# Convolution kernel with a wavelet branch: the order of image 0's low halves, of two residuals and of one copy, and two results moved to GpSimd

## The chip, the cores and the metric

The kernel runs on one core of a Trainium2 chip. The metric is device time in microseconds (us) of one execution, as the median of the runs. Engines: TensorE (PE) does matmuls, VectorE (DVE), ScalarE (ACT) and GpSimd (POOL) do elementwise work, SyncE (SP) issues most of the DMAs and ScalarE the rest.

## The reference, cut to what matters

The input `x` has 4 images of 32 channels, 96 x 96. Two branches are added to it, one after the other:

```python
x = x + L0(gn(x), sigma_x, sigma_y, opacity)   # splat: a sum over 48 x 48 patches with Gaussian kernels, clipped to 0..1
x = x + L1(gn(x), dw_w, dw_b, pw_w, pw_b, cv_w, cv_b)

def L1(x, ...):
    ll, ch, cv, cd = haar_dwt(x)                # four 48 x 48 subbands of each channel: 128 channels
    t = stack of the transposed subbands        # [4, 128, 48, 48]
    t = conv2d(t, dw_w, groups=128, pad=1) + dw_b     # depthwise 3 x 3
    t = conv2d(t, pw_w, 1 x 1) + pw_b
    t = conv2d(t, cv_w, 3 x 3, pad=1) + cv_b
    t = gelu(t)
    return haar_idwt(the four subbands of t, transposed back)
```

`gn` takes one mean and one variance for each image and channel (32 groups of one channel). `haar_dwt` forms sums and differences of neighbouring rows and columns, `haar_idwt` undoes it the same way. Everything is float32 outside of the matmuls.

## The kernel before, in words

**Layout.** In the first branch a tile is one column half of a pair of images: tile 0 and 1 are the left and right halves of images 0 and 1, tile 2 and 3 those of images 2 and 3; the 128 partitions hold 2 images x 2 row halves x 32 channels. In the second branch the 128 partitions are the subband channels of one image, and the work goes image by image, b = 0 to 3.

**First branch.** TensorE turns the pixels and sums them against the kernels (`splat`, line 861), ScalarE clips at zero from PSUM into `r_sb` (`clip_low`, line 663, five groups of rows for each tile), and VectorE takes the minimum with 1 and adds to `x_sb` (`residual(t, i)`, line 1021, in two row parts of 960 and 1344 columns). Each residual raises `x1_done`. Behind both parts of a tile come its row and column sums, which make the subbands in `hp` (`row_sums` and `column_sums`, lines 365 to 378): for tiles 2 and 3 on GpSimd (`sums`, line 542), which waits for `x1_done`. ScalarE squares the result for the variance (`squares`, line 674).

**Between the branches.** SyncE copies subbands from `hp` to `ht` (`subbands(t)`, line 432, four DMAs of 288 KB for each tile, behind `cols_done`), and the sums for the mean and variance to the partitions that need them (`moments(q)`, line 420, four small DMAs for each pair of images). VectorE works out the scale (`image_moments`, line 1091), and GpSimd (left half) and ScalarE (right half) normalise into the padded image `tpad` (`normalise_subbands`, lines 560 and 690).

**Second branch, for image b.** ScalarE begins the depthwise sum with tap 0 and the bias (`tap0`, line 700); VectorE adds the eight other taps (`depthwise`, `last_tap`, lines 1105 to 1122, the last one in six row groups). The sum of image 0 lies in SBUF (`acc0`), those of images 1 to 3 in PSUM banks 2 to 7. Each row group is then split into two float16 halves for TensorE: ScalarE writes the high half (`depth_hi`, line 716), VectorE subtracts it from the sum and writes the low half (`depth_lo`, line 1124). TensorE convolves in five row groups (`convolve`, line 922) into banks 0 and 1 in turn; the pointwise convolution is folded into its weights. ScalarE applies GELU (`gelu`, line 726) and issues the DMA that spreads the activations back over all partitions (`gelu_back`, `yp_in`).

**Result.** GpSimd makes the first sums of images 0 to 2 (`first_sums`, line 573), in `k1`. VectorE does the rest (`result(b)`, line 1138): the second sums of images 2 and 3, two column additions into `k2` (L1156), and two additions of half of `k2` to the residual in `r_sb` (L1164). It raises `res_done`; SyncE stores the image (`store`, line 466) and loads the residual of image b + 2 into the same half of `r_sb` (`residual_in`, line 443), which waits for that store. The lower half of image 3 goes another way: three inverse matmuls on TensorE (L966), `low_result` on VectorE (line 1168) and stores on ScalarE's and SyncE's queues.

**Order.** Every engine's list is written out by hand, and an engine takes its instructions strictly in that order; a `wait_ge` holds all that stands behind it. The lists that the change touches: VectorE from `depthwise(0)` on (lines 1241 to 1263), ScalarE from the clips of tile 3 on (lines 796 to 803), GpSimd from `first_sums` on (line 614), SyncE from `subbands(0)` on (lines 492 to 500), and TensorE's wait ahead of the first convolution (line 956), which asks for all 20 clips (`relu_done`).

## Time and profile before

| What | Value |
|---|---|
| median of 3 runs | 258.3 us (256.62 to 259.56) |
| profiled execution | 257.98 us, its span 256.2 us |
| TensorE busy | 206.8 us, 81% of the span |
| VectorE busy | 210.7 us, 82% |
| ScalarE busy | 108.6 us, 42% |
| GpSimd busy | 88.5 us, 35% |

The span runs from the first instruction to the last; the executions' own times are the device's and stand a little above it. All times inside the profile count from the span's start. A busy share is an average over stages that have different limits, and idle time of an engine costs something only where another waits for it. Lines such as L1128 are lines of the kernel before. An instruction on VectorE or GpSimd that is held by something inside the engine counts as busy, so it shows as a long instruction and not as a wait.

### The profile page before, as it was taken

How to read it: one execution, taken by the hardware profiler on the slowest of the kernel's cores; microseconds unless marked ns; L12 is line 12 of the kernel's file. 1: busy time of each engine (PE TensorE's matmuls, PEld its weight loads, DVE VectorE, ACT ScalarE, POOL GpSimd, SP SyncE). 2: the span in 40 equal slices, each digit the busy share in tenths (PEclk: the TensorE clock that was granted, in tenths of full speed). 3: DMA queues.
4: the chain of work that ended last, by engine and by line, in shares of the span. 5: the costliest groups of instructions: out<-in, count | busy, mean ns of one | idle time of the engine just before them, and what ended most of it. 6: DMA issues, size and time to landing. Idle time of an engine off the chain costs nothing.

```text
span 256.2 us, 3452 instructions
## 1 busy us (share of the span) xinstructions
PE 206.8 (81%) x1349; PEld 128.1 (50%) x1349; DVE 210.7 (82%) x264; ACT 108.6 (42%) x179; POOL 88.5 (35%) x70
## 2 busy tenths in 40 slices
PE   1003899799999999991993994999999999999920
PEld 1002678478878888780441442444454445444500
DVE  2599878994699659999999776799889999993842
ACT  2516897314886293315069513832173125111100
POOL 0847999915500340005949121460000700210000
PEclk9999999999999999997698899799999999999995
DMA  7999300000050720000000499988322221869697
GB/s 190 226 229 188 101 3 0 0 9 4 4 188 12 135 54 0 3 0 1 0 0 3 62 197 235 232 201 127 69 47 49 46 46 38 140 180 210 184 240 209
DMA packets 12996, 24.73 MB, mean 97 GB/s; under 512 B 6690, under 2 KB 7732, under 8 KB 11828
## 3 DMA queue, kind: packets, MB, share of 16 engines
q1 hardware_dynamic: 9716, 19.58, 34.4%
q10 hardware_dynamic: 3264, 4.93, 8.6%
q8 instruction: 10, 0.16, 0.4%
q14 instruction: 6, 0.05, 0.1%
HBM read 6.16 MB, written 4.72 MB: 42 GB/s over the span
## 4 chain that ended last, share of the span: by engine, by line
DVE 39%; PE 21%; DMA 10%; ACT 10%; POOL 8%; SPq 7%; issue 3%; ACTq 1%; DVEq 0%; POOLq 0%
PE psum L936 16%; DVE psum L1107 9%; DVE acc L1107 9%; POOL kt L539 7%; DVE xt_u L1128 6%; DMA out_dram<-r_sb 4%; PE psum L879 3%; ACT cst L686 3%; DMA x_sb<-in_x_dram 3%; SPq L470 2%; SPq L454 2%; DMA ht<-hp 2%; DVE x_sb L1029 2%; DVE small L984 1%; DVE r_sb L1164 1%
## 5 line engine op out<-in xcount | busy, mean ns | idle before, releaser
L936 PE MATMUL psum<-xt_u,cv_t 128*128 128x470 f16 (+5 forms) x540 | 112.5, 367 | 13.2 <-DVE xt_u L1128 9.2
L936 PEld LDWEIGHTS psum<-xt_u,cv_t 128*128 128x128 f16 x540 | 52.1, 100 | 64.2 <-issue 15.0
L879 PE MATMUL psum<-kt,xt_u 128*128 128x280 f16 (+14 forms) x648 | 75.6, 274 | 1.9 <-POOL kt L539 1.8
L1107 DVE SCALAR_TENSOR_TENSOR psum<-xh_t,dwc,psum 128x2304 f32<-128x2304 f32 (+2 forms) x45 | 66.3, 1499 | 2.3 <-ACT psum L713 1.5
L879 PEld LDWEIGHTS psum<-kt,xt_u 128*128 128x128 f16 x648 | 59.1, 99 | 16.4 <-POOL kt L539 2.6
L733 ACT ACTIVATE kt<-psum,small 128x480 f32<-128x480 f32 (+1 forms) x20 | 14.7, 734 | 61.3 <-PE psum L936 61.3
L1107 DVE SCALAR_TENSOR_TENSOR acc<-xh_t,dwc,acc 128x2304 f32<-128x2304 f32 (+2 forms) x15 | 22.4, 1533 | 4.2 <-ACT acc L713 4.0
L671 ACT ACTIVATE r_sb<-psum,small 128x480 f32<-128x480 f32 (+1 forms) x20 | 12.0, 638 | 28.1 <-PE psum L879 28.1
L582 POOL TENSOR_TENSOR hp<-kt 128x1152 f32<-128x1152 f32 x3 | 7.9, 2636 | 46.4 <-DMA kt<-kt 46.4
L857 PE MATMUL psum<-cst,xh_t 128*128 128x128 f32 x72 | 13.3, 314 | 4.8 <-POOL xh_t L532 3.5
L1164 DVE SCALAR_TENSOR_TENSOR r_sb<-ht,r_sb 128x1152 f32<-128x1152 f32 (+1 forms) x8 | 9.3, 1206 | 8.4 <-DMA r_sb<-x_sb 8.3
L1029 DVE SCALAR_TENSOR_TENSOR x_sb<-r_sb,x_sb 128x960 f32<-128x960 f32 (+1 forms) x8 | 11.8, 1478 | 5.0 <-ACT r_sb L671 5.0
L1018 DVE TENSOR_TENSOR xt_u<-psum,xt_u 128x512 f16<-128x512 f32 (+1 forms) x20 | 12.3, 633 | 4.0 <-ACT xt_u L651 3.8
L369 POOL TENSOR_TENSOR r_sb<-x_sb 128x1152 f32<-128x1152 f32 x2 | 5.5, 2758 | 28.8 <-DVE x_sb L1029 28.8
L539 POOL TENSOR_TENSOR kt<-hp,kt 128x812 f16<-128x812 f32 (+8 forms) x10 | 14.7, 1496 | 0.0
L686 ACT ACTIVATE cst<-x_sb,small 128x480 f32<-128x480 f32 (+1 forms) x20 | 13.5, 677 | 2.2 <-DVE x_sb L1029 1.5
L539 POOL TENSOR_TENSOR kt<-ht,kt 128x728 f16<-128x728 f32 (+6 forms) x8 | 13.5, 1720 | 0.3 <-ACT kt L643 0.2
L713 ACT ACTIVATE psum<-xh_t,dwc 128x768 f32<-128x768 f32 x9 | 8.5, 984 | 10.8 <-DVE small L1089 10.7
L857 PEld LDWEIGHTS psum<-cst,xh_t 128*128 128x128 f32 x72 | 9.3, 160 | 6.8 <-POOL xh_t L532 3.6
L651 ACT ACTIVATE xt_u<-psum 128x512 f16<-128x512 f32 (+1 forms) x20 | 10.9, 550 | 3.9 <-PE psum L857 3.8
L724 ACT ACTIVATE xt_u<-psum 128x384 f16<-128x384 f32 x18 | 8.4, 491 | 9.5 <-DVE psum L1107 8.1
L1128 DVE TENSOR_TENSOR xt_u<-psum,xt_u 128x384 f16<-128x384 f32 x18 | 9.4, 550 | 3.3 <-ACT xt_u L724 3.3
(126 smaller groups left out, 205.4 us busy)
## 6 DMA issues: line engine op xcount, KB each, us to landing
ht<-hp SPq DMA_DIRECT2D x16, 288.0 KB, 5.9
kt<-kt ACTq DMA_DIRECT2D x12, 288.0 KB, 4.5
r_sb<-x_sb SPq DMA_DIRECT2D x12, 288.0 KB, 6.3
out_dram<-r_sb SPq DMA_DIRECT2D x12, 288.0 KB, 4.8
x_sb<-in_x_dram SPq DMA_DIRECT2D x8, 288.0 KB, 7.7
x_sb<-in_x_dram SPq DMA_DIRECT2D x4, 576.0 KB, 16.3
cvw<-in_L_conv_cv_w_dram SPq DMA_DIRECT2D x1, 576.0 KB, 19.0
x_sb<-x_sb SPq DMA_DIRECT2D x2, 288.0 KB, 5.0
```

The source lines that it names most:

```text
L539: pool.tensor_tensor(kt[:, 1, KOFF[n]:KOFF[n + 1]], slot(n), kt[:, 0, KOFF[n]:KOFF[n + 1]], ALU.subtract).then_inc(kt_lo_done, 1)
L671: act.activation(r_sb[:, t % 2, r0 * PATCH:r1 * PATCH], bank_splat[g][:, 0:n], ACT.Relu, scale=espl).then_inc(relu_done, 1)
L686: act.activation(waste[:, 0:(r1 - r0) * PATCH].rearrange("p (h w) -> p h w", w=PATCH), x_pix(q)[:, r0:r1, nbc * PATCH:(nbc + 1) * PATCH], ...
L733: act.activation(y[b % 2][:, r0 * PATCH:r1 * PATCH], bank_out[n % 2][:, 0:(r1 - r0) * PATCH], ACT.Gelu, bias=gbias, scale=cscale).then_inc ...
L857: last = pe.transpose(bank_tr[TR_BANK[at]][:, P * s:P * (s + 1)], xh[t % 2][:, j, RB * a:RB * (a + 1), :], ident)
L879: last = pe.matmul(o[:, lo - r0:hi - r0, c0:c1], xt[:, xs, t % 2, n, :], src[:, lo - ROWS[a][0]:hi - ROWS[a][0], :], start=(first and (xs, ...
L936: last = pe.matmul(o[:, h0 - r0:h1 - r0, c0:c1], cv_t[:, ws, t, :], u[:, b % 2, us, h0 + dr:h1 + dr, c0 + dc:c1 + dc], start=(t == TAP_ORD ...
L1018: dve.tensor_tensor(lo, bank_tr[TR_BANK[TB * t + m]][:, 0:len(ch) * P], hi, ALU.subtract).then_inc(xt_lo_done, 1)
L1029: dve.scalar_tensor_tensor(xv, r, 1.0, xv, ALU.min, ALU.add, accum_out=mom[:, at:at + 1]).then_inc(x1_done, 1)
L1107: return dve.scalar_tensor_tensor(rows, tap_in(b, t)[:, g0:g1], tap_w(t), rows, ALU.mult, ALU.add)
L1128: dve.tensor_tensor(rows[:, 1], depth(b)[:, g], rows[:, 0], ALU.subtract).then_inc(u_lo_done, 1)
L1164: ins = dve.scalar_tensor_tensor(xv, k2b[:, dc].rearrange("p (h w) -> p h w", w=PATCH), 0.5, xv, ALU.mult, ALU.add)
```

## The change

Five edits. VectorE's list does `depth_lo(0, g)` and the GELU bias right behind image 0's last taps, and `residual(2, 1)` behind them, just ahead of tile 3's residuals. ScalarE's list puts image 0's high halves ahead of the last two clips of tile 3, and the first GELU between tile 2's squares; TensorE's first convolution waits for 18 clips instead of 20. SyncE's list puts `subbands(2)` ahead of `moments(1)`. Results 0 and 1 leave VectorE for GpSimd, each behind its `first_sums`; there the factor 0.5 is an instruction of its own, on `k2` in place, and the two additions to `r_sb` follow. VectorE keeps results 2 and 3 as `last_sums`, which starts its own subtraction only when `res_done` has reached b - 1.

```diff
--- before.py
+++ after.py
@@ -303,6 +303,7 @@
         LO_AFTER = {5: [(0, 0), (0, 1), (0, 2)], 6: [(0, 3)], 7: [(0, 4)],
                     12: [(1, 0)], 13: [(1, 1)], 14: [(1, 2)], 16: [(1, 3)], 17: [(1, 4)]}
         RIGHT_AFTER = 6
+        POOL_RESULTS = 2
         LOWER_TURN = NJ * HALF // RB // 4
 
         def quarter(b):
@@ -376,6 +377,16 @@
             ev, od = rs[:, :, :, 0:PATCH:2], rs[:, :, :, 1:PATCH:2]
             eng.tensor_tensor(dst[:, 0:2], ev, od, ALU.add)
             return eng.tensor_tensor(dst[:, 2:4], ev, od, ALU.subtract)
+
+        def columns_back(eng, b):
+
+            kb = piece(k1[b % 2], b)
+            k2b = k2[:, 0:4 * quarter(b) * PATCH].rearrange("p (x n) -> p x n", x=2)
+            for dc, op in enumerate((ALU.add, ALU.subtract)):
+                ins = eng.tensor_tensor(k2b[:, dc].rearrange("p (h r w) -> p r h w", r=2, w=PATCH),
+                                        kb[:, 0:4:2].rearrange("p r (h w) -> p r h w", w=PATCH),
+                                        kb[:, 1:4:2].rearrange("p r (h w) -> p r h w", w=PATCH), op)
+            return ins
 
         def hp_tile(t):
 
@@ -492,8 +503,8 @@
             subbands(0)
             moments(0)
             subbands(1)
+            subbands(2)
             moments(1)
-            subbands(2)
             subbands(3)
             residual_in(0)
             residual_in(1)
@@ -583,6 +594,23 @@
                 if b < B - 2:
                     ins = pool.tensor_tensor(kb[:, 2:4], yb[:, 0:4:2], yb[:, 1:4:2], ALU.subtract)
                 ins.then_inc(k1_done, 1)
+
+            def result(b):
+
+                pool.wait_ge(k1_done, b + 1)
+                if b == 0:
+                    pool.wait_ge(tpad_left, B)
+                    pool.wait_ge(tpad_right, B)
+                else:
+                    pool.wait_ge(res_done, b)
+                link(columns_back(pool, b))
+                link(pool.tensor_scalar(k2, k2, 0.5, None, ALU.mult))
+                pool.wait_ge(x1_in[b], 64)
+                for dc in range(2):
+                    xv = r_sb[:, b % 2, :].rearrange("p (h w) -> p h w", w=W)[:, :, dc:W:2]
+                    k2b = k2[:, SUB * dc:SUB * (dc + 1)].rearrange("p (h w) -> p h w", w=PATCH)
+                    ins = pool.tensor_tensor(xv, k2b, xv, ALU.add)
+                ins.then_inc(res_done, 1)
 
 
             pool.wait_ge(const_in, 16)
@@ -611,9 +639,10 @@
             subband_scale(1)
             normalise_subbands(2)
             normalise_subbands(3)
-            first_sums(0)
-            for b in range(1, B - 1):
+            for b in range(POOL_RESULTS):
                 first_sums(b)
+                result(b)
+            first_sums(2)
 
 
         @block.scalar
@@ -793,13 +822,15 @@
                     act.activation(edge_w[0:KE, :], bank_edge, ACT.Copy)
                 act.activation(cv_t[:, 0, taps[0]:taps[-1] + 1, :].rearrange("p t o -> p (t o)"),
                                bank_tr[m][:, 0:len(taps) * P], ACT.Copy).then_inc(w_hi_done, 1)
-            for g in range(1, NG):
-                clip_low(3, g)
+            clip_low(3, 1)
+            clip_low(3, 2)
             depth_hi(0)
+            clip_low(3, 3)
+            clip_low(3, 4)
             tap0(1)
             squares(2, 0)
+            gelu_back(0, range(1))
             squares(2, 1)
-            gelu_back(0, range(1))
             squares(3, 0)
             squares(3, 1)
             gelu_back(0, range(1, NG))
@@ -953,7 +984,7 @@
             pe.wait_ge(edge_ready, 1)
             pe.matmul(bank_all, edge_w[0:KE, :], edge[0:KE, ALL:ALL + 1], start=True, stop=True,
                       skip_group_check=True).then_inc(all_done, 1)
-            pe.wait_ge(relu_done, TILES * NG)
+            pe.wait_ge(relu_done, TILES * NG - 2)
             for b in range(B):
                 convolve(b)
 
@@ -1135,29 +1166,22 @@
                     if g >= 2:
                         depth_lo(b, g - 2)
 
-            def result(b):
+            def last_sums(b):
 
                 kb = piece(k1[b % 2], b)
-                if b >= B - 2:
-                    dve.wait_ge(yp_in[b], 64)
-                    yb = piece(yp[b % 2], b)
-                    if b == B - 1:
-                        dve.tensor_tensor(kb[:, 0:2], yb[:, 0:4:2], yb[:, 1:4:2], ALU.add)
-                    link(dve.tensor_tensor(kb[:, 2:4], yb[:, 0:4:2], yb[:, 1:4:2], ALU.subtract))
+                dve.wait_ge(yp_in[b], 64)
+                dve.wait_ge(res_done, b - 1)
+                yb = piece(yp[b % 2], b)
+                if b == B - 1:
+                    dve.tensor_tensor(kb[:, 0:2], yb[:, 0:4:2], yb[:, 1:4:2], ALU.add)
+                link(dve.tensor_tensor(kb[:, 2:4], yb[:, 0:4:2], yb[:, 1:4:2], ALU.subtract))
                 if b < B - 1:
                     dve.wait_ge(k1_done, b + 1)
-                if b == 0:
-                    dve.wait_ge(tpad_left, B)
-                    dve.wait_ge(tpad_right, B)
-                else:
-                    dve.wait_ge(res_done, b)
-                k2b = k2[:, 0:4 * quarter(b) * PATCH].rearrange("p (x n) -> p x n", x=2)
-                for dc, op in enumerate((ALU.add, ALU.subtract)):
-                    ins = dve.tensor_tensor(k2b[:, dc].rearrange("p (h r w) -> p r h w", r=2, w=PATCH),
-                                            kb[:, 0:4:2].rearrange("p r (h w) -> p r h w", w=PATCH),
-                                            kb[:, 1:4:2].rearrange("p r (h w) -> p r h w", w=PATCH), op)
+                dve.wait_ge(res_done, b)
+                ins = columns_back(dve, b)
                 link(ins)
                 dve.wait_ge(x1_in[b], 64)
+                k2b = k2[:, 0:4 * quarter(b) * PATCH].rearrange("p (x n) -> p x n", x=2)
                 xr = r_sb[:, b % 2, 0:4 * quarter(b) * PATCH].rearrange("p (h w) -> p h w", w=W)
                 for dc in range(2):
                     xv = xr[:, :, dc:W:2]
@@ -1242,10 +1266,10 @@
             weights_lo()
             for g in range(ND):
                 last_tap(0, g)
-            residual(2, 1)
             for g in range(ND):
                 depth_lo(0, g)
             gelu_bias()
+            residual(2, 1)
             residual(3, 0)
             residual(3, 1)
             depthwise(1, 1, 6)
@@ -1256,9 +1280,8 @@
             finish_depth(2)
             depthwise(3)
             finish_depth(3)
-            result(0)
-            for b in range(1, B):
-                result(b)
+            for b in range(POOL_RESULTS, B):
+                last_sums(b)
             for step, rows in enumerate(LOW):
                 low_result(step, *rows)
```

## Rows read from the trace of the kernel before

**Rows 1.** Chain of waits, 112 to 162: start, length (us), what.

```profile
116.79 1.48 DVE x_sb L1029 x2
118.27 11.49 DVE xt_u L1128 x6
...
156.70 0.68 ACT kt L733
...
160.13 1.38 PE psum L936 x3
```

**Rows 2.** Views of lines 1128 and 1156: ns min/median/max of one, first and last start.

```profile
L1128 DVE TENSOR_TENSOR xt_u<-psum,xt_u x18: 546/550/558, 158.5 to 215.3; 128x384 f16<-128x384 f32 x18
L1128 DVE TENSOR_TENSOR xt_u<-acc,xt_u x6: 546/2456/2978, 118.2 to 129.2; 128x384 f16<-128x384 f32 x6
...
L1156 DVE TENSOR_TENSOR ht<-hp x8: 753/1350/3773, 215.7 to 242.2; 128x1152 f32<-128x1152 f32 x6, 128x576 f32<-128x576 f32 x2
```

**Rows 3.** Stretches: busy us of PE, PEld, DVE, ACT, POOL (instructions); clock, DMA share, GB/s.

```profile
118.30:128.90 10.60, 7.12 (x28) 3.05 (x29) 10.60 (x5) 0.96 (x3) 10.44 (x4) 0.68 0.00 1
132.50:142.10 9.60, 5.62 (x23) 2.12 (x22) 9.49 (x6) 9.17 (x22) 9.41 (x4) 0.86 0.01 2
123.30:126.50 3.20, 3.20 (x12) 1.41 (x12) 3.20 (x2) 0.00 (x0) 3.12 (x3) 0.61 0.00 0
160.10:163.00 2.90, 2.87 (x9) 0.99 (x10) 2.88 (x6) 1.90 (x4) 0.54 (x1) 0.50 1.05 260
216.00:243.20 27.20, 27.20 (x144) 13.44 (x142) 21.96 (x17) 3.68 (x5) 2.64 (x1) 1.00 0.79 176
```

**Rows 4.** Timeline of GpSimd: start, length (us), idle before it and who ended that.

```profile
159.29 1.35 POOL L566 TENSOR_SCALAR xh_t<-ht,small 128x1152 f32<-128x1152 f32 x1 [7.88 <-issue]
...
197.95 2.63 POOL L582 TENSOR_TENSOR hp<-kt 128x1152 f32<-128x1152 f32 x1 [27.23 <-DMA kt<-kt]
...
222.32 2.64 POOL L582 TENSOR_TENSOR hp<-kt 128x1152 f32<-128x1152 f32 x1 [19.15 <-DMA kt<-kt]
```

**Rows 5.** Timeline of VectorE, images 1 to 3.

```profile
132.36 13.49 DVE L1107 SCALAR_TENSOR_TENSOR psum<-xh_t,dwc,psum 128x768 f32<-128x768 f32 x7
148.48 0.19 DVE L1097 TENSOR_TENSOR small<-small 128x30 f32<-128x30 f32 x1 [2.62 <-DMA small<-small]
...
149.65 6.98 DVE L1107 SCALAR_TENSOR_TENSOR psum<-xh_t,dwc,psum 128x2304 f32<-128x2304 f32 x5
158.53 0.56 DVE L1128 TENSOR_TENSOR xt_u<-psum,xt_u 128x384 f16<-128x384 f32 x1 [1.90 <-ACT xt_u L724]
...
190.94 20.53 DVE L1107 SCALAR_TENSOR_TENSOR psum<-xh_t,dwc,psum 128x768 f32<-128x768 f32 x12
```

**Rows 6.** Timeline of TensorE, its last work.

```profile
243.00 2.10 PE L966 MATMUL psum<-kt,x_sb 128*128 128x288 f32 x6
```

**Rows 7.** Timeline of VectorE, the tail.

```profile
237.51 2.63 DVE L1164 SCALAR_TENSOR_TENSOR r_sb<-ht,r_sb 128x1152 f32<-128x1152 f32 x2 [4.75 <-DMA r_sb<-x_sb]
...
247.89 3.43 DVE L1175 TENSOR_TENSOR x_sb<-psum,x_sb 64x288 f32<-64x288 f32 x6
```

**Rows 8.** Timeline of ScalarE.

```profile
116.68 2.58 ACT L724 ACTIVATE xt_u<-acc 128x384 f16<-128x384 f32 x6
130.00 2.83 ACT L713 ACTIVATE psum<-xh_t,dwc 128x768 f32<-128x768 f32 x3 [10.74 <-DVE small L1089]
...
233.03 0.75 ACT L733 ACTIVATE kt<-psum,small 128x480 f32<-128x480 f32 x1 [4.95 <-PE psum L936]
```

**Rows 9.** Timeline of SyncE's queue: DMA issues.

```profile
83.69 4.81 SPq L441 DMA_DIRECT2D ht<-hp  x4
142.85 2.50 SPq L428 DMA_DIRECT2D small<-small  x4
145.45 12.01 SPq L441 DMA_DIRECT2D ht<-hp  x8
```

**Rows 10.** The page's DMA issues: count, KB each, median us to landing.

```profile
kt<-kt ACTq DMA_DIRECT2D x4, 144.0 KB, 4.6
```

## The prediction

> **What bounds the kernel now.** I read the chain of waits first, then the timelines of VectorE and GpSimd side by side, then single stretches. The chain [rows 1] shows what holds up image 0's convolution: after its last taps VectorE does one residual of tile 2 (1.48 us), and then the six low halves of image 0 take 11.49 us. Such a subtraction costs 0.55 us where the depthwise sum lies in PSUM, and has a median of 2.46 us for image 0, whose sum lies in SBUF [rows 2]. The residual just ahead of them is what starts GpSimd on tile 2's row and column sums, and from 118.3 to 128.9 both engines are busy without a break, GpSimd with 4 instructions, VectorE with 5 [rows 3]: a VectorE instruction with both operands in SBUF gets its turn only between two of GpSimd's. The same is seen at the end: L1156 costs 1.35 us, and once 3.77 [rows 2], beside GpSimd's L582 at 222.32 [rows 4]. A VectorE instruction with one operand in PSUM is not held: in 132.5 to 142.1 GpSimd is busy for 9.41 us and VectorE, on image 1's taps, for 9.49 of 9.60 [rows 3].
>
> Behind that stands VectorE's own work. Image 1's taps start at 132.36, stop for 2.62 us at the DMA that brings the moments of tiles 2 and 3, go on at 149.65, and stop for 1.90 us at ScalarE's high halves [rows 5]; ScalarE was still held by image 0, whose last GELU begins at 156.70, and TensorE starts image 1 at 160.13 [rows 1]. From then on it hardly rests (the last image's 27.20 us are all busy [rows 3]), so its end, 243.1, is the start of image 1 plus 83. The tail is not TensorE's: the inverse matmuls end at 245.1 [rows 6], but VectorE, which makes all four results, waits 4.75 us for image 2's residual, then for image 3's, and begins the 3.43 us of low results only at 247.89 [rows 7]. Stores end the span at 256.2.
>
> **Part 1: image 0's low halves first.** The last taps end at 116.8. ScalarE makes the six high halves beside them from 116.68 on, in 2.58 us [rows 8], and VectorE follows at 0.5 us each, as GpSimd is idle: they end near 119.8, where they now end near 129.8. Two clips of tile 3 go behind the high halves; the lowered count of `relu_done` lets TensorE's first groups go without them. TensorE starts image 0 near 118 and needs the 27 us of the last image, plus some 2 for a low clock: it ends near 147, not 156.7. ScalarE's bias part of image 1, which waited 10.74 us and took 2.83 from 130.0 on [rows 8], comes at 120 to 123. Then come ten squares and the first GELU with its table load, whose order among themselves changes too: all but the last square took 9.2 us of ScalarE [rows 3], so they end near 133, ahead of what waits for them below.
>
> **Part 2: residuals later.** Tile 2's second residual ends at 121.4 (1.48). Tile 3's two follow with both operands in SBUF, so they meet the sums that GpSimd has just been released to do. The first has 960 columns where the other has 1344, so 1.1 us, and slips in as GpSimd starts; the second waits out one GpSimd instruction (2.64) and takes 1.5: 126.7. If both are held, 129.4. Image 1's taps so start at 126.7, not 132.36; the first seven instructions (13.49 us [rows 5]) end at 140.2. GpSimd's sums of tile 2 need 9.4 us alone [rows 3] plus the 2.6 that VectorE puts in between: they end at 133.5, later than now; tile 3's end at 143, about as now.
>
> **Part 3: tile 2's subbands ahead of the moments.** SyncE waits for 133.5, issues four subband copies and then the four moments. Four such issues took 4.81 us at 83.69 and 6.0 (half of 12.01) from 145.45 on; the moments were in 5.63 us after their first issue (142.85 to 148.48 [rows 5, 9]). I take 4.8, as the queues are empty at 133: 133.5 + 4.8 + 5.6 = 143.9. VectorE is ready at 140.2 and waits 3.7 us: the step that is moved ahead costs it that, as the moments alone would be in by 139. The ends are 140.8, where the moments' issues end, and 146.6, with copies at 1.5 us each and 1.5 for traffic. What the step gives is tile 2's copies 12 us earlier, so the left half of image 2, which GpSimd normalises at 159.29 [rows 4], is no longer close to its due time.
>
> The Trainium skill ("DMA: Bandwidth & Descriptors", Queues, rings and completion order) says that each ring takes up its descriptors in order, which speaks against this step: the moments would stand behind 1.1 MB of subbands. By it the sum would move toward the late case of the first rival. No small copy stands behind large ones in this trace, so it can't be checked here.
>
> **Sum to the start of image 1.** The moments are in 4.6 us earlier (148.48 to 143.9), and ScalarE's stop of 1.90 goes, since image 0 ends at 147 and the high halves are due at 151: 160.1 - 6.5 = 153.6. TensorE has then stood still for 6.5 us and comes back at a low clock. After 3.4 us of rest it was granted 0.50 in 160.1 to 163.0, after the 5.8 ahead of image 0 still 0.61 in 123.3 to 126.5 [rows 3], so a longer rest leaves it low for longer; I add 0.8. VectorE's images 2 and 3 move by 6.5 with their waits in place. TensorE ends 5.7 earlier, at 237.4.
>
> **Part 4: results 0 and 1 on GpSimd.** Each is two additions of 1152 columns (2.64), a scaling of 2304 in place (L566 has 1.35 for 1152, so 2.7), and two more additions: 13.3 us [rows 4]. Bounds: 12.1, with the 2.35 that the four sums have on average [rows 3] for each addition, and twice 13.3, as no row has GpSimd write every second column of `r_sb`; the middle goes by the nearest row, the same sums of the same size. Result 0 starts near 163, when ScalarE has normalised image 3. Result 1 follows the first sums of image 1 (now from 197.95 on, then from some 191.5, 5.3 long) and ends at 210. Image 2's last sums need it only at 222.3 - 5.7 + 2.6 + 1.4 = 220.6, GpSimd's and VectorE's sums being done one after the other there, so there are 10 us in hand; beyond them residual 3, behind store 1, would slip too. All else on GpSimd's queue behind them is the first sums of image 2. VectorE loses both results from its end, and the loads of residuals 2 and 3 are over before they are used, so the stops of [rows 7] go.
>
> **The tail.** Image 3's activations: the GELU of 233.03 (0.75 [rows 8]), an issue of 0.6 and 4.6 to land [rows 10] make 239.0, less 5.7 is 233.3. Six VectorE instructions at 0.75 (half of 1.35 and the fixed part) end at 237.8, when the first inverse is ready. Six low results at 0.57 end at 241.2, now 251.3. The stores took 4.9 behind the last one; image 3's own store no longer stands just ahead of them on SyncE's queue, so 4.5. Span 245.7. The profiled run took 257.98 for its span of 256.2, so 1.8 more: **247.5 us**. It stands 0.1% under the median of 258.3, which I let be: -4.2%.
>
> **Rivals.** (1) The moments come late. At 146.6 image 1 starts only 3.8 earlier and the run takes 250.2; SyncE waits for GpSimd, and GpSimd for its turn with VectorE. Against it are the empty queues at 133. Chance 0.18. Early ones (140.8) would give 244.4: 0.10.
> (2) The front gains and the tail doesn't, because residual 3, the stores or image 3's activations keep the end where it is behind TensorE: 258.0 - 5.7 = 252.3. Against it: the loads wait for result 0, which ends at 177, not 221. Chance 0.08.
> (3) Slower: GpSimd's results take VectorE's turns from the taps of images 2 and 3. They add 26.6 us of GpSimd time, all beside those taps. If each held the taps as the sums held the low halves, the run would take 247.5 + 26.6 = 274; it is slower than before by over 1% from 13.4 of the 26.6 on. Against it are the taps beside GpSimd in [rows 3], and 20.53 us of taps at 190.94 with the two additions of 197.95 inside [rows 4, 5]; 13.49 for its first seven instructions leaves 7.0 for two whole taps and three short ones, the 6.98 that the same five took at 149.65, away from any of GpSimd's additions. Chance 0.03. The Trainium skill ("Perfetto Trace Analysis", Optimizing Scalar/DVE Operations) warns that moving work between these two engines might not help, as they share a read port; these rows speak against it for operands in PSUM.
> (4) Little comes of it: image 1 is held where it is by something that no row shows, and the tail alone yields 2 us: 256. Chance 0.05.
>
> **Numbers.** The forecast has 0.56, (1) 0.28 on its two sides, (2) 0.08, (4) 0.05, (3) 0.03. About 1% is what a measurement of this kernel can tell from no change. Faster by over 1%: 0.92; within 1%: 0.05; slower: 0.03. The range of 8 in 10 takes in the early moments with a smaller loss of clock, the late ones and (2): 243.5 to 252.3.
>
> **What would show it.** In the new trace: image 0's low halves at 0.5 us each, over before 120.5; tile 3's second residual at about 4 us; VectorE waiting 1 to 6 us for the moments; no stop before image 1's low halves; image 1 on TensorE at 153 to 155; GpSimd's results 13 us each, with the twelve tap instructions of an image still at 20.5; low results right behind the inverse matmuls. I am wrong if taps stretch beside GpSimd, if result 1 ends after 220, or if image 1 starts after 157.

## The result and the profile after

The changed kernel takes 249.84 us (median of 4 runs, 249.52 to 250.0) against 258.93 (median of 4, 256.62 to 260.24): a ratio of 0.9657, 95% interval 0.9583 to 0.973. The forecast was 247.5, inside a range of 243.5 to 252.3. The profiled execution took 249.52 us for a span of 247.7, so the gain there is 8.5 us of span. In three of the kernels further below one run of four was a slow one (results_on_vector 257.51, only_results_moved 254.97, which is the profiled one, scaling_forms 244.07 us): their medians hold it, their ratios don't. In the changed kernel's line numbers the low halves are L1159, residuals L1060, taps L1138, GpSimd's results L386, L607 and L612, the moments' copies L439, the subbands' L452, the convolution L967, VectorE's own second sums of image 2 L1177 and the low results L1199.

VectorE's timeline of the changed kernel (start, length in us, and in brackets the idle time before it and who ended it) answers to [rows 5, 7]:

```profile
117.01 2.89 DVE L1159 TENSOR_TENSOR xt_u<-acc,xt_u 128x384 f16<-128x384 f32 x6
...
122.50 3.98 DVE L1060 SCALAR_TENSOR_TENSOR x_sb<-r_sb,x_sb 128x1344 f32<-128x1344 f32 x1
...
126.42 13.50 DVE L1138 SCALAR_TENSOR_TENSOR psum<-xh_t,dwc,psum 128x768 f32<-128x768 f32 x7
147.30 0.19 DVE L1128 TENSOR_TENSOR small<-small 128x30 f32<-128x30 f32 x1 [7.39 <-DMA small<-small]
...
148.47 6.98 DVE L1138 SCALAR_TENSOR_TENSOR psum<-xh_t,dwc,psum 128x2304 f32<-128x2304 f32 x5
155.36 0.55 DVE L1159 TENSOR_TENSOR xt_u<-psum,xt_u 128x384 f16<-128x384 f32 x1
...
161.34 20.53 DVE L1138 SCALAR_TENSOR_TENSOR psum<-xh_t,dwc,psum 128x768 f32<-128x768 f32 x12 [1.54 <-ACT psum L742]
...
225.55 2.62 DVE L386 TENSOR_TENSOR ht<-hp 128x1152 f32<-128x1152 f32 x2 [2.57 <-POOL hp L593]
...
241.48 3.43 DVE L1199 TENSOR_TENSOR x_sb<-psum,x_sb 64x288 f32<-64x288 f32 x6 [2.13 <-PE psum L997]
```

Image 0's six low halves now take 2.89 us instead of 11.49 [rows 1]. The held instruction is tile 3's second residual: 3.98 us. The taps of image 1 start 5.9 us earlier than before. Then VectorE stands for 7.39 us at the moments, where it stood for 2.62; they come at 147.30, only 1.2 us earlier. The stop before image 1's low halves is gone, the one before image 2's taps is as it was, and the twelve taps take 20.53 us beside GpSimd's results as without them [rows 5].

GpSimd's timeline, with the two sums of tile 2 that VectorE cuts into, result 0 and the end of result 1 [rows 4]:

```profile
121.58 3.48 POOL L370 TENSOR_TENSOR r_sb<-x_sb 128x1152 f32<-128x1152 f32 x1 [28.07 <-DVE x_sb L1060]
125.03 3.95 POOL L371 TENSOR_TENSOR r_sb<-x_sb 128x1152 f32<-128x1152 f32 x1
...
167.35 5.24 POOL L386 TENSOR_TENSOR ht<-hp 128x1152 f32<-128x1152 f32 x2 [2.24 <-ACT xh_t L727]
172.69 6.07 POOL L607 TENSOR_SCALAR ht<-ht 128x2304 f32<-128x2304 f32 x1
178.84 5.31 POOL L612 TENSOR_TENSOR r_sb<-ht,r_sb 128x1152 f32<-128x1152 f32 x2
199.75 2.63 POOL L593 TENSOR_TENSOR hp<-kt 128x1152 f32<-128x1152 f32 x1 [15.60 <-DMA kt<-kt]
...
216.47 5.30 POOL L612 TENSOR_TENSOR r_sb<-ht,r_sb 128x1152 f32<-128x1152 f32 x2
```

A result is two pairs of additions at 2.64 and a scaling of 6.07 us, 16.8 in all.

SyncE's queue in the changed kernel [rows 9]:

```profile
133.26 5.64 SPq L452 DMA_DIRECT2D ht<-hp  x4
139.01 4.64 SPq L439 DMA_DIRECT2D small<-small  x4
...
190.84 4.56 SPq L465 DMA_DIRECT2D r_sb<-x_sb  x4
...
242.43 2.83 SPq L363 DMA_DIRECT2D out_dram<-x_sb  x3
```

ScalarE's timeline: its last GELU of image 0, and the issue of its last copy of image 1's activations:

```profile
145.50 0.67 ACT L762 ACTIVATE kt<-psum,small 128x384 f32<-128x384 f32 x1 [3.72 <-PE psum L967]
...
191.15 0.56 ACTq L776 DMA_DIRECT2D kt<-kt  x1
```

TensorE's timeline at the start of images 0 and 1 and at the inverse matmuls [rows 6]:

```profile
118.17 0.77 PE L967 MATMUL psum<-xt_u,cv_t 128*128 128x480 f16 x3 [1.73 <-DVE xt_u L1159]
...
156.96 1.38 PE L967 MATMUL psum<-xt_u,cv_t 128*128 128x480 f16 x3 [11.49 <-DVE xt_u L1159]
...
240.79 2.10 PE L997 MATMUL psum<-kt,x_sb 128*128 128x288 f32 x6
```

TensorE starts image 0 at 118.17 instead of 121.78, ends it at 145.5, and rests for 11.49 us for VectorE. Image 1 starts 3.2 us earlier than before, and the inverse matmuls only 2.2 (240.79 against 243.00). The stretches behind the long rest (columns as in [rows 3]) show where the last microsecond goes:

```profile
157.00:160.00 3.00, 3.00 (x10) 1.08 (x11) 2.81 (x6) 2.04 (x3) 1.41 (x2) 0.50 0.95 215
160.00:164.00 4.00, 4.00 (x17) 1.77 (x16) 2.66 (x3) 3.06 (x4) 4.00 (x2) 0.73 0.80 175
```

The granted clock is 0.50 (1.2 GHz) to 160, as it was behind the rest of 3.4 us [rows 3], but still 0.73 on average over the next 4 us. Image 1's first group takes 8.19 us to its GELU at 165.15, against 7.23 before (160.13 to 167.36).

From the start of the inverse matmuls to the end of the span it is 6.9 us, against 13.2. So of 8.5 us, 2.2 come from the front and 6.3 from the tail.

### The profile page after: what moved, and what is told of

Same layout as the page of the kernel before. It is cut to its first block, busy times and chain, and to the rows that moved or that the text cites. A ratio compares the mean times of both kernels' runs of the same rounds, so it can differ in the third digit from the quotient of the medians.

```text
span 247.7 us, 3456 instructions
## 1 busy us (share of the span) xinstructions
PE 204.6 (83%) x1349; PEld 127.9 (52%) x1349; DVE 194.2 (78%) x256; ACT 108.9 (44%) x179; POOL 123.6 (50%) x80
## 4 chain that ended last, share of the span: by engine, by line
PE 44%; DVE 13%; issue 13%; POOL 12%; SPq 7%; DMA 6%; ACT 4%; DVEq 0%; POOLq 0%
PE psum L967 33%; PE psum L910 8%; POOL kt L550 7%; SPq L452 3%; DVE psum L1138 3%; DMA x_sb<-in_x_dram 3%; SPq L439 3%; DMA ht<-hp 2%; DMA small<-small 2%; POOL r_sb L371 2%; DVE small L1015 2%; POOL r_sb L370 1%; PE psum L888 1%; ACT kt L672 1%; DVE x_sb L1199 1%
## 5 line engine op out<-in xcount | busy, mean ns | idle before, releaser
L967 PE MATMUL psum<-xt_u,cv_t 128*128 128x470 f16 (+5 forms) x540 | 110.0, 362 | 13.2 <-DVE xt_u L1159 13.2
L967 PEld LDWEIGHTS psum<-xt_u,cv_t 128*128 128x128 f16 x540 | 51.7, 99 | 62.6 <-DVE xt_u L1159 11.8
L1138 DVE SCALAR_TENSOR_TENSOR psum<-xh_t,dwc,psum 128x2304 f32<-128x2304 f32 (+2 forms) x45 | 66.3, 1498 | 2.3 <-ACT psum L742 1.5
L1138 DVE SCALAR_TENSOR_TENSOR acc<-xh_t,dwc,acc 128x2304 f32<-128x2304 f32 (+2 forms) x15 | 22.4, 1528 | 4.1 <-ACT acc L742 3.9
L370 POOL TENSOR_TENSOR r_sb<-x_sb 128x1152 f32<-128x1152 f32 x2 | 6.1, 3062 | 28.1 <-DVE x_sb L1060 28.1
L1060 DVE SCALAR_TENSOR_TENSOR x_sb<-r_sb,x_sb 128x960 f32<-128x960 f32 (+1 forms) x8 | 14.0, 1771 | 5.0 <-ACT r_sb L700 4.9
L888 PE MATMUL psum<-cst,xh_t 128*128 128x128 f32 x72 | 13.3, 313 | 4.5 <-POOL xh_t L543 3.5
L593 POOL TENSOR_TENSOR hp<-kt 128x1152 f32<-128x1152 f32 x3 | 9.0, 2996 | 15.6 <-DMA kt<-kt 15.6
L565 POOL TENSOR_TENSOR small<-small,cst 128x2 f32<-128x2 f32 x2 | 1.4, 722 | 24.7 <-DVE small L1134 24.7
L607 POOL TENSOR_SCALAR ht<-ht 128x2304 f32<-128x2304 f32 x2 | 12.1, 6048 | 0.2
L386 POOL TENSOR_TENSOR ht<-hp 128x1152 f32<-128x1152 f32 x4 | 10.5, 2643 | 2.3 <-ACT xh_t L727 2.2
```

The costliest lines, as they stand in the source:

```text
L607: link(pool.tensor_scalar(k2, k2, 0.5, None, ALU.mult))
L888: last = pe.transpose(bank_tr[TR_BANK[at]][:, P * s:P * (s + 1)], xh[t % 2][:, j, RB * a:RB * (a + 1), :], ident)
L967: last = pe.matmul(o[:, h0 - r0:h1 - r0, c0:c1], cv_t[:, ws, t, :], u[:, b % 2, us, h0 + dr:h1 + dr, c0 + dc:c1 + dc], start=(t == TAP_ORD ...
L1060: dve.scalar_tensor_tensor(xv, r, 1.0, xv, ALU.min, ALU.add, accum_out=mom[:, at:at + 1]).then_inc(x1_done, 1)
L1138: return dve.scalar_tensor_tensor(rows, tap_in(b, t)[:, g0:g1], tap_w(t), rows, ALU.mult, ALU.add)
```

## The experiments

Ratios are against the kernel before, which ran beside each. "Inverse" is the start of the inverse matmuls in the profiled execution, "tail" what follows to the end of the span. The starts are good to about 1.5 us: TensorE begins image 0 between 118.2 and 119.7 in the nine profiles whose low halves come early, though no edit touches what lies ahead of it.

| Kernel | Time, us | Ratio, 95% interval | Inverse | Tail |
|---|---|---|---|---|
| before | 258.93 | 1 | 243.0 | 13.2 |
| changed | 249.84 | 0.966 (0.958 to 0.973) | 240.8 | 6.9 |
| results_on_vector | 255.73 | 0.981 (0.973 to 0.990) | 241.1 | 13.2 |
| only_results_moved | 253.97 | 0.974 (0.964 to 0.984) | 246.2 | 6.9 |
| moments_first | 244.71 | 0.942 (0.936 to 0.949) | 235.9 | 6.9 |
| moments_used_later | 244.20 | 0.942 (0.934 to 0.950) | 235.6 | 7.0 |
| moments_first_residual_first | 251.76 | 0.971 (0.966 to 0.976) | 243.0 | 7.0 |
| gpsimd_released_later | 244.32 | 0.944 (0.938 to 0.949) | 235.4 | 7.2 |
| all_three | 242.37 | 0.936 (0.930 to 0.942) | 236.2 | 6.9 |
| scaling_forms | 242.48 | 0.932 (0.924 to 0.941) | 231.6 | 6.9 |
| fast_scaling_only | 249.18 | 0.960 (0.952 to 0.967) | 240.5 | 6.9 |
| high_halves_before_gelu | 239.47 | 0.924 (0.918 to 0.929) | 230.9 | 7.1 |

**moments_first: what makes the moments late?**

```diff
             subbands(1)
+            moments(1)
             subbands(2)
-            moments(1)
             subbands(3)
```

> The changed kernel with moments(1) ahead of subbands(2) again on SyncE; all else as changed. Theory (the four subband issues and the copies queued ahead make the moments late): the squares end at 133.1, so the moments are issued at 133.1 to 135.6 and in by 139; VectorE, ready at 139.9, waits under 1 us instead of 7.4; image 1 starts on TensorE near 149.8 instead of 157.0 and the run takes 242 to 244 us. Rival (the moments are late because of what they wait for, or of traffic that is there anyway): they land at 144 or later, image 1 starts at 154 or later, 247 us or more. A second rival: image 2's subbands become late in their place, VectorE stops longer than 1.5 us before image 2's taps, and the gain is half.

244.71 us, 5.1 less than the changed kernel. The view of the moments' line, for the changed kernel and then for this one (ns min/median/max of an issue; us from issue to landing):

```profile
L439 SPq DMA_DIRECT2D small<-small x4: 605/1016/1872, 139.0 to 143.0; - x4
...
DMA to landing us min/median/max: 3.7/4.5/5.7
```

```profile
L439 SPq DMA_DIRECT2D small<-small x4: 544/605/612, 133.5 to 135.4; - x4
...
DMA to landing us min/median/max: 1.8/2.7/4.1
```

Behind the subbands an issue takes up to 1.87 us instead of 0.61, and a landing 4.5 instead of 2.7; the copies' own issues add 5.6. In VectorE's timeline the wait is gone:

```profile
126.98 13.49 DVE L1138 SCALAR_TENSOR_TENSOR psum<-xh_t,dwc,psum 128x768 f32<-128x768 f32 x7
140.51 0.70 DVE L1128 TENSOR_TENSOR small<-small 128x30 f32<-128x30 f32 x1
...
141.52 1.72 DVE L1131 SCALAR_TENSOR_TENSOR small<-small 128x2 f32<-128x2 f32 x1
...
143.75 6.98 DVE L1138 SCALAR_TENSOR_TENSOR psum<-xh_t,dwc,psum 128x2304 f32<-128x2304 f32 x5
```

The release at 133 is the same in both, so the lateness is the copies', and what they wait for costs nothing. The gain is 5 and not 7.4 us because two of the moments' small instructions, of 0.2 us each with both operands in SBUF, take 0.70 and 1.72 beside GpSimd's sums, which now run at that time. Image 1 starts at 152.2, not 149.8. VectorE's stop before image 2's taps stays at 1.53, so the second rival falls: sending tile 2's subbands ahead bought nothing.

**moments_used_later: who waits behind the wait?** SyncE's order as changed.

```diff
-            depthwise(1, 1, 6)
+            depthwise(1)
             image_moments(1)
-            depthwise(1, 6)
```

> The changed kernel with VectorE's image_moments(1) behind taps 6 and 7 of image 1 instead of ahead of them; SyncE's order as changed. Theory (the wait costs what is queued behind it on VectorE): the two taps fill 5.3 of the 7.4 us, VectorE waits 2.1 us at 145.2, image 1 starts near 151.7 on TensorE; image 2's left half is then normalised at 155 and VectorE's stop before image 2 grows from 1.5 to 3 us: 245 to 247 us. Rival (image 2 needs the scale as early as it has it): the stop before image 2 takes back all 5 us, 249 to 250 us.

244.20 us, as little as with the moments first; 245 to 247 had been expected. In VectorE's timeline image 1's taps run through, and the moments' arithmetic behind them costs its 1.2 us, as GpSimd has ended its sums by then:

```profile
127.39 18.81 DVE L1138 SCALAR_TENSOR_TENSOR psum<-xh_t,dwc,psum 128x768 f32<-128x768 f32 x9
...
149.87 0.56 DVE L1159 TENSOR_TENSOR xt_u<-psum,xt_u 128x384 f16<-128x384 f32 x1 [0.81 <-ACT xt_u L753]
...
155.85 20.53 DVE L1138 SCALAR_TENSOR_TENSOR psum<-xh_t,dwc,psum 128x768 f32<-128x768 f32 x12 [1.53 <-ACT psum L742]
```

So the cost of the late moments was that two taps of image 1 stood behind a wait they do not need; the scale is wanted only by image 2. The expectation took the loss too high in two places: VectorE no longer waits for the moments at all, where 2.1 us had been expected, and image 2's taps start at 155.85 with the usual stop of 1.5, not 3.

**results_on_vector and only_results_moved: what is each half worth?** The first puts `result(0)` and `result(1)` of the kernel before back into VectorE's list of the changed kernel; the second is the kernel before with only these moved:

```diff
+            for b in range(POOL_RESULTS):      # GpSimd
+                first_sums(b)
+                result(b)
+            first_sums(2)
...
-            result(0)                          # VectorE
-            for b in range(1, B):
-                result(b)
+            for b in range(POOL_RESULTS, B):
+                last_sums(b)
```

> The changed kernel with results 0 and 1 back on VectorE; all else as changed. Theory (the tail is bound by VectorE's results and the store and load behind result 0): TensorE ends as in the changed kernel (241), but 40.4 us pass from the end of VectorE's last low half (213.6) to the end of the span, as in the kernel before: span 254, time 255.8 us. Rival (the tail followed TensorE's end anyway): 250 to 251 us.

> The kernel before with results 0 and 1 on GpSimd and no other part of the change. Theory: TensorE ends at 243.1 as before, and the tail behind it is the changed kernel's 6.7 us: span 249.9, time 251.7 us, so most of the change's gain of 9 comes from this part. Rival (the two parts need each other): result 1 ends at about 223 on GpSimd, the load of residual 3 slips, 254 us or more. Rival (GpSimd's results slow VectorE's taps): the twelve tap instructions of images 2 and 3 take over 21 us.

255.73 and 253.97 us. The tail is 13.2 us wherever VectorE makes results 0 and 1, and 6.9 to 7.2 wherever GpSimd makes them, whatever the front does. VectorE's timeline of results_on_vector shows why, as [rows 7] did: both waits are for residuals that are loaded behind store 0 and store 1.

```profile
235.55 2.63 DVE L1177 SCALAR_TENSOR_TENSOR r_sb<-ht,r_sb 128x1152 f32<-128x1152 f32 x2 [4.72 <-DMA r_sb<-x_sb]
...
244.74 1.43 DVE L1177 SCALAR_TENSOR_TENSOR r_sb<-ht,r_sb 128x576 f32<-128x576 f32 x2 [3.76 <-DMA r_sb<-x_sb]
```

The span of results_on_vector is the 254 that was forecast (254.3). For only_results_moved 251.7 was forecast, with TensorE ending as before; by its ratio it is 252.1 on the 258.9 of the kernel before. In its profiled execution the inverse matmuls start at 246.2, 3.2 us later than before: 1.7 of them are there when image 1 starts (161.86 against 160.13), and 1.4 come from the clock behind it (the 27 matmuls after image 1's first three take 7.73 us against 6.30). The tail is 6.9 us all the same, so the rival in which residual 3 slips falls although its 254 is near the median, and the twelve taps take 20.53 us, so the rival with slower taps falls too. By the ratios the results alone are worth 2.6%, the rest alone 1.9% and both 3.4%; the intervals are too wide to say whether they add up.

**moments_first_residual_first: what are the early low halves worth?** On moments_first:

```diff
+            residual(2, 1)
             for g in range(ND):
                 depth_lo(0, g)
             gelu_bias()
-            residual(2, 1)
```

> The kernel with moments(1) ahead of subbands(2) (run moments_first, 244.7 us), and in VectorE's list residual(2, 1) ahead of image 0's low halves again, as in the kernel before. Theory (GpSimd's sums hold VectorE's low halves, and with the moments early nothing covers it): the six low halves take 11.5 us again, image 1's taps start at 132.9 instead of 127.0, no wait for the moments, image 1 starts near 156 on TensorE instead of 152.2, 248 us. Rival (the low halves' place is hidden, the ends are set elsewhere): 244 to 245 us.

251.76 us, 7.1 worse, where 3 were expected. VectorE's timeline:

```profile
118.70 11.57 DVE L1159 TENSOR_TENSOR xt_u<-acc,xt_u 128x384 f16<-128x384 f32 x6
...
149.72 0.19 DVE L1128 TENSOR_TENSOR small<-small 128x30 f32<-128x30 f32 x1 [3.36 <-DMA small<-small]
```

The low halves take 11.57 us again. The second line I had not expected: ScalarE's bias part of image 1 waits for the GELU bias, which stands behind the held halves on VectorE, and all squares stand behind it on ScalarE; so SyncE can send the moments only at 143.34, not 133.54. The low halves' place sets the moments' time too.

**gpsimd_released_later: does the held residual cost?** On moments_first:

```diff
-                pool.wait_ge(x1_done, 2 * (t + 1))
+                pool.wait_ge(x1_done, 2 * TILES)
```

> The kernel with moments(1) ahead of subbands(2), and GpSimd's sums of tiles 2 and 3 wait for all four residuals of their pair (x1_done of 8), so that none of VectorE's residuals runs beside them. Theory: tile 3's second residual falls from 4.0 to 1.55 us, image 1's taps start 2.4 us earlier, GpSimd starts 2.5 us later but ends its first sums at the same time, as nothing cuts in. VectorE gets to image_moments at 138.1, where it may wait 0 to 1 us and its small instructions, with both operands in SBUF, are held beside GpSimd as they were in moments_first (3.2 us instead of 1.2): image 1 starts near 150, 242 to 243 us. Rival (GpSimd's later start moves image 2's subbands and VectorE stops longer ahead of image 2's taps): 244.5 us or more.

244.32 us, no gain. The residual falls to 1.55 us as expected. But VectorE, earlier at the moments, waits 1.12 us for them, and GpSimd's sums, moved later, hold two of the moments' small instructions, as VectorE's timeline shows:

```profile
123.09 1.55 DVE L1060 SCALAR_TENSOR_TENSOR x_sb<-r_sb,x_sb 128x1344 f32<-128x1344 f32 x1
...
139.75 1.84 DVE L1131 SCALAR_TENSOR_TENSOR small<-small 128x2 f32<-128x2 f32 x1
141.63 2.03 DVE L1132 TENSOR_TENSOR small<-small 128x2 f32<-128x2 f32 x1
```

Image 1 starts at 152.45, against 152.23 with the moments first. What VectorE does at the time, not whether GpSimd works, decides what is lost. The rival expected a longer stop ahead of image 2's taps; it is 1.53 us as in the others.

**all_three, scaling_forms: the three together.**

> Moments first on SyncE, GpSimd released after all four residuals, and image_moments(1) behind taps 6 and 7. Theory (each removes its own stop): taps of image 1 run from 124.6 to 143.4, the moments' arithmetic takes 1.2 us as GpSimd has ended its sums or 2 to 3 if not, image 1 starts at 148 to 149 on TensorE, which has then rested 2 to 3 us: 241 us. Rival (image 2 is next: its subbands arrive at 150 whatever VectorE does, and ScalarE's bias part comes behind them): VectorE's stop ahead of image 2's taps grows to 3 us or more, 242.5 to 244 us.

> As all_three, with another form of GpSimd's scaling of k2, which took 6.05 us for 2304 elements where the normalising instruction took 1.35 for 1152: result 0 scales with two immediates (times 0.5, plus 0), result 1 with a scalar from a tile (times -0.5, and the additions subtract). Theory (an immediate scalar or a single operation takes a slower way than the normalising form with two scalars from tiles): one of the two falls to 2.7 us. Rival (in place, or this size, is what is slow): both stay at 6. The whole time is that of all_three within 0.5%, since result 1 is not on the path that sets the end.

242.37 and 242.48 us. Image 1 starts at 152.0 in all_three, not at 148 to 149, and neither theory named the reason: VectorE stops for 3.17 us at ScalarE's high halves, as ScalarE waits for TensorE's last group of image 0. Its timelines of VectorE and TensorE:

```profile
150.39 0.56 DVE L1159 TENSOR_TENSOR xt_u<-psum,xt_u 128x384 f16<-128x384 f32 x1 [3.17 <-ACT xt_u L753]
```

```profile
120.55 7.01 PE L967 MATMUL psum<-xt_u,cv_t 128*128 128x423 f16 x27
...
152.00 1.38 PE L967 MATMUL psum<-xt_u,cv_t 128*128 128x480 f16 x3 [3.46 <-DVE xt_u L1159]
```

TensorE's timeline of scaling_forms, whose front has the same lists:

```profile
120.25 5.47 PE L971 MATMUL psum<-xt_u,cv_t 128*128 128x423 f16 x27
...
150.16 0.78 PE L971 MATMUL psum<-xt_u,cv_t 128*128 128x480 f16 x3 [3.46 <-DVE xt_u L1163]
...
151.02 5.47 PE L971 MATMUL psum<-xt_u,cv_t 128*128 128x423 f16 x27
```

The clock differs between the two already in image 0: the same 27 matmuls take 7.01 us in all_three (granted clock 0.55 from 121 to 124) and 5.47 in scaling_forms (1.00). So half of the stop at the high halves was the clock's: it is 1.59 us in scaling_forms. There TensorE rests for the same 3.46 us ahead of image 1, but its first three matmuls then take 0.78 us, not 1.38, and the next 27 take 5.47, not 7.59; the inverse matmuls begin 4.6 us earlier. Of these 4.6 some 4.3 are the clock's (1.5 in image 0, 2.7 in image 1). The profiled run of all_three is the slowest of its five (244.88 us, the others 242.2 to 243.2), that of scaling_forms the fastest of its four, which spread from 240.3 to 244.1; so the two medians agree, as was expected.

GpSimd's timeline has the two forms of the scaling:

```profile
167.90 2.11 POOL L608 TENSOR_SCALAR ht<-ht 128x2304 f32<-128x2304 f32 x1
...
197.78 6.13 POOL L610 TENSOR_SCALAR ht<-ht,cst 128x2304 f32<-128x2304 f32 x1
```

With two operations and immediates 2304 elements take 2.11 us; with one operation and a scalar from a tile 6.13, the 6.07 of the one operation with an immediate. Working in place and this size are not slow, nor is the kind of the scalar; the form with one operation is.

**fast_scaling_only: did the slow scaling cost time?** On the changed kernel:

```diff
-                link(pool.tensor_scalar(k2, k2, 0.5, None, ALU.mult))
+                link(pool.tensor_scalar(k2, k2, 0.5, 0.0, ALU.mult, ALU.add))
```

> The changed kernel with GpSimd's scaling written with two immediates (times 0.5, plus 0), nothing else. Theory (the 4 us that each result on GpSimd costs more than predicted are hidden): the scaling takes 2.1 us, result 1 ends near 218 instead of 221.8, image 2's sums start 2 us earlier, and the end, set by TensorE and the low results, stays: 249.8 us within 0.5%. Rival (result 1's end is on the path through stores and residual 3): 246 to 248 us.

249.18 us, 0.960 against 0.966 with intervals that overlap: the 4 us in each result were hidden.

**high_halves_before_gelu: the next stop.** All three, the fast scaling, and on ScalarE:

```diff
-            gelu_back(0, range(1, NG))
+            gelu_back(0, range(1, NG - 1))
             depth_hi(1)
+            gelu_back(0, range(NG - 1, NG))
```

> As all_three with the fast scaling, and on ScalarE the high halves of image 1 ahead of image 0's last GELU, for which ScalarE waits until TensorE has ended image 0 (148.5). Theory: VectorE's stop of 3.2 us before image 1's low halves goes, image 1 starts on TensorE at 149 right behind image 0, TensorE rests under 2 us there and keeps its clock; image 2's subbands (here at 152 to 154) are the next thing that VectorE waits for: 238 to 240 us. Rival (image 2's late subbands take all of it back): 240 to 242 us, with a stop of over 3 us before image 2's taps.

239.47 us, 7.6% under the kernel before; the changed one was 3.4% under it, so this version beats both. VectorE no longer stops before image 1's low halves, and the rest of TensorE shrinks to 1.81 us. The clock was expected to hold behind it; the first three matmuls still take 0.78 us, but the next 27 take 7.15, not 5.47. VectorE's stop ahead of image 2's taps is 2.92 us where 1.5 was usual, which takes back 1.4 us. The timelines of VectorE, TensorE and ScalarE:

```profile
153.53 20.53 DVE L1139 SCALAR_TENSOR_TENSOR psum<-xh_t,dwc,psum 128x768 f32<-128x768 f32 x12 [2.92 <-ACT psum L742]
```

```profile
147.76 0.78 PE L968 MATMUL psum<-xt_u,cv_t 128*128 128x480 f16 x3 [1.81 <-DVE xt_u L1160]
...
230.85 2.10 PE L998 MATMUL psum<-kt,x_sb 128*128 128x288 f32 x6
```

```profile
149.64 0.67 ACT L762 ACTIVATE kt<-psum,small 128x384 f32<-128x384 f32 x1
...
151.02 1.40 ACT L727 ACTIVATE xh_t<-ht,small 128x1152 f32<-128x1152 f32 x1 [0.71 <-ACT kt L762]
```

The 1.4 us are the price of the move itself: the last GELU of image 0 and the issue behind it now stand on ScalarE between image 1's high halves and the right half of image 2 (149.64 to 151.02). Late subbands, which both theory and rival named, are not it: GpSimd normalises the left half of image 2, for which it needs all of that image's subbands, from 149.94 on.

## Why the prediction came out as it did

**Part 1, right but for one term.** Low halves over at 119.9 (119.8 forecast), TensorE at 118.2 (118), image 0 over at 145.5 (147), and no stop on ScalarE. The term that was not needed is the 2 us for a low clock in image 0: the granted clock was 1.00 from 118.1 to 122.0 behind a rest of 1.73 us. With the moments first, their place is worth 7.1 us.

**Part 2, right.** 3.98 us for the held residual (4.1), taps from 126.42 (126.7), GpSimd's sums over at 133.2 (133.5).

**Part 3, the step that failed by size.** The moments came at 147.3, not 143.9, and beyond the late end of 146.6; VectorE waited 7.4 us, not 3.7. The three terms: copies' issues 5.64 us where I took 4.8; the moments' own issues 4.64 where the 5.63 taken over from the trace held 2.50; from the last issue to the use 3.65 where it held 3.1. The price of 5.63 was that of moments *ahead* of 1.1 MB of copies, and I used it for moments behind them. The first rival had the late moments, but not the reason: it put them down to SyncE waiting for GpSimd, and GpSimd's sums were over at 133.2. The late end of the range had the right terms, copies at 1.5 us each (1.41 measured) and 1.5 for traffic, where 2.7 were needed (8.3 us from the moments' first issue to the use, less the 5.6). What I quoted from the Trainium skill ("DMA: Bandwidth & Descriptors", Queues, rings and completion order), that rings take descriptors in order, is in agreement with landings of 4.5 us behind the copies and 2.7 ahead of them, and should have priced the step. That the step looked wrong in itself was right: moments_first.

**The sum to image 1** was 153.6 and is 156.96, these 3.4 us. The low clock cost 0.96 more than before (0.8 forecast), and TensorE's end was 3.5 late by both. But that a longer rest leaves the clock low for longer, as I had read from two rows, is not what the runs show, so the 0.8 was luck. The 27 matmuls behind image 1's first three took 6.30, 7.73, 7.58 and 7.59 us behind a rest of 3.46 or 3.47 us (before, only_results_moved, moments_used_later, all_three), and 7.26, 6.59 and 6.40 behind one of 11.5 to 12.0 (changed, results_on_vector, fast_scaling_only).

**Part 4, wrong in two terms, neither on the path.** A result takes 16.8 us, not 13.3, through the scaling (6.07 for 2.7): L566's 1.35 for 1152 elements was another form of the instruction. And image 1's activations are in at 199.75, not 191.5. The last of their copies is issued at 191.15, 4.3 us later than the sum had it (193.36 less 6.5), mostly by the late front, and lands 8.5 us behind, as SyncE now loads residual 2 at the same time (190.84 to 195.4), which before came at 228; in results_on_vector, where nothing is loaded then, it is issued at 191.42 and lands in 4.8. Result 1 so ends at 221.8, beyond the 220 that I named as a sign against me, and 1.2 us beyond the 220.6 at which I had image 2's last sums need it: the 10 us of slack were used up. VectorE then waited 2.57 us for GpSimd's first sums of image 2 (225.55), but it had its last sums done early enough to wait 2.13 us for the inverse matmuls (241.48), so the end did not move; fast_scaling_only, with result 1 over at 216.8, is no faster beyond the noise. The third rival, taps held by GpSimd, falls: 20.53 us in every run. So for operands in PSUM the warning that I quoted from the Trainium skill ("Perfetto Trace Analysis", Optimizing Scalar/DVE Operations) does not bear; for both operands in SBUF it does, down to instructions of 0.2 us.

**The tail, put too long.** From the inverse matmuls to the end I had 8.4 us and it is 6.9. The stores end 2.8 us behind the last low result, not 4.5: SyncE's queue is free, so its low stores are issued from 242.43 on, as each low result is ready, and no longer behind image 3's own store.

The sum: 3.5 late in front, 1.5 early in the tail, a span of 247.7 for 245.7. That the forecast is within 1% is in part luck, as the two errors have nothing to do with each other and opposite signs. The first rival's time, 250.2, is nearer to 249.84 than the forecast is.

**Open.** Why the issue of a subband copy takes between 0.5 and 2.4 us, and that of a moments' copy 0.6 ahead of them and up to 1.87 behind them, was not tried. Nor is it shown what decides whether TensorE comes back from a rest of 3.46 us at the low clock: in all_three it did and in scaling_forms not. ScalarE's order and the 18 clips were not tried alone.

## What to carry to other kernels

Price a moved step with the queue as it will find it: the same four small copies took 5.6 us ahead of large ones and 8.3 behind them, plus the 5.6 of the large ones' own issues. When an engine waits for something, look at what stands behind the wait and does not need it: moving two taps ahead of the wait gained as much as removing it. And look for instructions with both operands in SBUF wherever GpSimd works; when its work is moved, they are what it will hold next.

## What the runs showed of the hardware

- A GpSimd `tensor_scalar` over 2304 float32 elements on each of 128 partitions took 2.11 us with two operations and immediates, and 6.03 to 6.13 with one operation, whether the scalar is an immediate or comes from a tile.
- VectorE instructions of 0.2 us with both operands in SBUF take up to 2.03 us beside GpSimd additions; taps that read and write PSUM keep their price to 0.01 us in 20.53.
- Behind a rest of 11.5 us TensorE stood at 0.50 of full clock (1.2 GHz) for the first 3 us and at 0.73 on average for the next 4; behind one of 3.46 or 3.47 us its first three matmuls took 1.38 us in four kernels (before, only_results_moved, moments_used_later, all_three) and 0.78 in one (scaling_forms).
- Behind a rest of 1.7 to 2.2 us ahead of image 0, the 27 matmuls that follow the first three took 5.47 us in five kernels (such as the changed one and scaling_forms), 6.42 in gpsimd_released_later, and 6.98 to 7.05 in three (moments_first, moments_used_later, all_three).
